# Both relation passes gather their first 64 tiles from the layer's input rows; the sums by relation are multiplied by the weights afterwards

## The edit

Tiles 0 to 63 of both relation passes are gathered from a new small table `tab_raw`, which holds the 128 floats of each node that enter the layer, and not from the table of 1024 columns. These 64 gathers are issued by GpSimd as soon as the raw rows are stored, while the table of products is made; the rows stay in spare SBUF (`raw_low`, `raw_pick`, `raw_rest`). In rounds 1 to 11 six such tiles a round are worked off between the quads: VectorE builds a one-hot of 1024 columns (relation and target), TensorE sums the raw rows by relation and target (two products of 512 columns), VectorE copies the sum to SBUF, TensorE multiplies it by the eight weights (eight products of 128 columns into one sum), and VectorE adds it to `acc`. Gathered rounds thus begin at round 1.

The stage that made the first table (`dense(1, ...)`) is gone. `sum_block` now first makes normalised rows for all 50 blocks in 13 steps and stores them raw, then does the 50 products of 1024 columns. For the second pass, 8 products are placed among the last round's quads and 42 behind them. Keys for the one-hot are made at the start of the first attention pass, and `pick`, whose space the raw rows use, is made again behind the last gather of the typed pass.

```diff
+RAW_AT = (0, 2, 5, 7, 10, 12)
+RAW_ROUNDS = ROUNDS - 2
+RAW = RAW_ROUNDS * len(RAW_AT)
...
+        tab_raw = {n: nc.dram_tensor(f"tab_raw{n}", (NP, D), f32).ap() for n in (1, 2)}
...
+        def quads_before(n):
+
+            return rounds_before(n) * SLOT_QUADS
...
-                gather_round(pool, n, table, width, used, before, q, False)
+            with pool.Fori(0, ROUNDS - 1 - first_round(n)) as q:
+                gather_round(pool, n, table, width, used, before, q + first_round(n), False)
             gather_round(pool, n, table, width, used, before, ROUNDS - 1, True)
...
+                raw_rest = tmp("raw_rest", [P, 3 * RAW_ROUNDS, P])
+                y, hid, hid_t = (raw_rest[:, m * 2 * BODY:(m + 1) * 2 * BODY, :]
+                                 .rearrange("p (n b) c -> p n b c", n=2) for m in range(3))
+                raw_low = low_rows[:, NP - 2 * RAW_ROUNDS * P:NP].rearrange("p (t c) -> p t c", c=P)
+                raw_pick = pick_words[:, 0:RAW_ROUNDS * P].rearrange("p (t c) -> p t c", c=P)
...
+                raw_hot, raw_sum, raw_got = stage[:, 0, :], stage[:, 1, :], stage[:, 2, 0:D]
...
                 def pe_rounds(pe, n):
-                    with pe.Fori(0, LAST) as q:
+                    with pe.Fori(0, LAST - first_round(n)) as q:
                         for j in range(SLOT_QUADS):
-                            pe_quad(pe, n, q, j)
+                            pe_quad(pe, n, q + first_round(n), j)
+                            if first_round(n) and j - 3 in RAW_AT:
+                                pe_raw_message(pe, n, q, RAW_AT.index(j - 3))
+                            if first_round(n) and j - 1 in RAW_AT:
+                                pe_raw_sum(pe, n, q, RAW_AT.index(j - 1))
 
                 def dve_rounds(dve, n):
-                    with dve.Fori(0, LAST) as q:
+                    with dve.Fori(0, LAST - first_round(n)) as q:
                         for j in range(-1, SLOT_QUADS):
                             if j + 1 < SLOT_QUADS:
-                                dve_build(dve, n, q, j + 1)
+                                dve_build(dve, n, q + first_round(n), j + 1)
+                            if first_round(n) and j - 2 in RAW_AT:
+                                dve_raw_empty(dve, n, q, RAW_AT.index(j - 2))
+                            if first_round(n) and j in RAW_AT:
+                                dve_raw_hot(dve, n, q, RAW_AT.index(j))
                             if j >= 0:
-                                dve_add(dve, n, q, j)
+                                dve_add(dve, n, q + first_round(n), j)
+                            if first_round(n) and j - 3 in RAW_AT:
+                                dve_raw_add(dve, n, q, RAW_AT.index(j - 3), j)
...
+                def dve_raw_hot(dve, n, q, r):
+
+                    dve.wait_ge(raw["summed"], nth_raw(n, q, r) + 1)
+                    dve.wait_ge(raw_in, n * SLOTS * 16)
+                    region, at = raw_slot(q, r)
+                    nc.vector.tensor_copy(raw_got, region[:, bass.ds(at, 1), :].rearrange("p o c -> p (o c)"))
+                    key = raw_key[:, bass.ds(q * len(RAW_AT) + r, 1), :].rearrange("p o r -> p (o r)")
+                    nc.vector.tensor_tensor(raw_hot.rearrange("p (r c) -> p r c", r=R),
+                                            iota_ps.unsqueeze(1).to_broadcast([P, R, P]),
+                                            key.unsqueeze(2).to_broadcast([P, R, P]),
+                                            ALU.is_equal).then_inc(raw["hot"], 1)
+
+                def pe_raw_sum(pe, n, q, r):
+
+                    pe.wait_ge(raw["hot"], nth_raw(n, q, r) + 1)
+                    pe.wait_ge(raw["emptied"], nth_raw(n, q, r) + 1)
+                    for lo in range(0, R * D, 512):
+                        last = nc.tensor.matmul(hot_ps[:, lo:lo + 512], raw_got, raw_hot[:, lo:lo + 512], start=True,
+                                                stop=True)
+                    last.then_inc(raw["summed"], 1)
+
+                def dve_raw_empty(dve, n, q, r):
+
+                    dve.wait_ge(raw["summed"], nth_raw(n, q, r) + 2)
+                    dve.wait_ge(raw["multiplied"], nth_raw(n, q, r) + 1)
+                    nc.vector.tensor_copy(raw_sum, hot_ps).then_inc(raw["emptied"], 1)
+
+                def pe_raw_message(pe, n, q, r):
+
+                    pe.wait_ge(raw["emptied"], nth_raw(n, q, r) + 2)
+                    pe.wait_ge(raw["added"], nth_raw(n, q, r) + 1)
+                    for m in range(R):
+                        last = nc.tensor.matmul(msg_ps, w_rel[n - 1][:, m * D:(m + 1) * D],
+                                                raw_sum[:, m * P:(m + 1) * P], start=m == 0, stop=m == R - 1)
+                    last.then_inc(raw["multiplied"], 1)
+
+                def dve_raw_add(dve, n, q, r, j):
+
+                    _, first = nc.values_load_multi_w_load_instructions(
+                        base_row[0:1, bass.ds(q * len(RAW_AT) + r, 1)], engines=(mybir.EngineType.DVE,), min_val=0,
+                        max_val=N, skip_runtime_bounds_check_because="base_row is the minimum of a node's number and N")
+                    dve.wait_ge(raw["multiplied"], nth_raw(n, q, r) + 2)
+                    dve.wait_ge(added, quads_before(n) * QT + 2 * QT + ((q + 1) * SLOT_QUADS + j + 1) * QT)
+                    at = acc[:, bass.ds(first[0], P)]
+                    nc.vector.tensor_tensor(at, at, msg_ps, ALU.add).then_inc(raw["added"], 1)
+                    dve.wait_ge(raw["added"], nth_raw(n, q, r) + 2)
+                    settle(dve)
+
+                def pool_raw(pool, n):
+
+                    for m, landed in enumerate(raw_stored):
+                        pool.wait_ge(landed, 16 * n * len(range(m, NBODY, 2)))
+                        settle(pool)
+                    if n == 1:
+                        pool.wait_ge(w["back"], nth(1, NBODY))
+                    else:
+                        pool.wait_ge(raw["hot"], RAW)
+                    settle(pool)
+                    for t in range(SLOTS):
+                        region, at = raw_slot(t // len(RAW_AT), t % len(RAW_AT))
+                        nc.gpsimd.indirect_dma_start(
+                            out=region[:, at, :], out_offset=None, in_=tab_raw[n][:, :],
+                            in_offset=bass.IndirectOffsetOnAxis(ap=idx_src[:, t:t + 1], axis=0),
+                        ).then_inc(raw_in, 16)
 
...
+                def pe_wide(pe, n, m):
+                    if n == 1:
+                        pe.wait_ge(w["hidden"], nth(1, m // BODY + 1))
+                    else:
+                        pe.wait_ge(two["finished"], m // BODY + 1)
+                    if n > 1 or m >= 2:
+                        pe.wait_ge(wide["emptied_act"], (n - 1) * NB + m - 1)
+                        pe.wait_ge(wide["emptied_dve"], (n - 1) * NB + m - 1)
+                    for lo in range(0, R * D, 512):
+                        last = nc.tensor.matmul(wide_ps(n, m)[:, lo:lo + 512], acc[:, m * P:(m + 1) * P],
+                                                w_rel[n - 1][:, lo:lo + 512], start=True, stop=True)
+                    last.then_inc(wide["multiplied"], 1)
...
+                def sp_raw(sp, n, i):
+                    if n == 1:
+                        sp.wait_ge(w["normed"], nth(1, i + 1))
+                    else:
+                        sp.wait_ge(two["copied"], i + 1)
+                    sp.dma_start(raw_of[n][:, i * BODY:i * BODY + blocks_of(i), :],
+                                 hid[:, i % 2, 0:blocks_of(i), :]).then_inc(raw_stored[i % 2], 16)
...
+                def act_finish2(act, i):
+                    quad_done(act, 1, i + LAG if i + LAG < SLOT_QUADS else SLOT_QUADS - 1)
+                    nc.scalar.activation(acc[:, cols_of(i)], acc[:, cols_of(i)],
+                                         ACT.Relu).then_inc(two["finished"], 1)
+
+                def pe_turn2(pe, i):
+                    pe.wait_ge(two["finished"], i + 1)
+                    if i == 0:
+                        pe.wait_ge(raw["added"], 1 + RAW)
+                    else:
+                        pe.wait_ge(two["copied"], i)
+                        last = nc.tensor.transpose(raw_ps(i)[:, k * P:(k + 1) * P], acc[:, m * P:(m + 1) * P],
+                                                   ident[:, :])
+                    last.then_inc(two["turned"], 1)
+
+                def act_copy2(act, i):
+                    act.wait_ge(two["turned"], i + 1)
+                    raw_slot_free(act, 2, i)
+                    nc.scalar.copy(flat_of(hid, i), raw_ps(i)).then_inc(two["copied"], 1)
...
+                def pe_turn1(pe, i):
+                    if i >= 1:
+                        pe.wait_ge(one["divided"], i)
+                    for k in range(blocks_of(i)):
+                        m = i * BODY + k
+                        last = nc.tensor.matmul(den_ps(i)[:, k * H:(k + 1) * H], den[:, m * P:(m + 1) * P],
```

(170 more changed lines are left out.)

262 lines of the change are left out of this document (153 added, 109 removed).

## What the kernel has to compute

```python
x = x + gat0(h, ...)                         # attention, 4 heads
h = relu(layernorm(x))
# relation layer, twice: x = relu(agg + x @ SW + b)
xt = einsum('nd,rde->rne', x, W)             # W: 8 x 128 x 128
agg = segment_sum(xt[rel, src], dst)
...
x = x + relation_layers(h, ...)
h = relu(layernorm(x));  x = x + typed_layer(h, ...)   # 2 edge types
h = relu(layernorm(x));  x = x + gat3(h, ...)
```

## Where the time went without the edit

| | value |
|---|---|
| time, median of 3 runs (range) | 5741.85 us (5741.14 to 5744.06) |
| the profiled execution's own time | 5740.39 us |
| its span | 5738.5 us |
| busy share of PE, PEld, DVE, ACT, POOL | 53, 41, 50, 14, 69% |
| first relation table, from the end of the attention layer to the first gather | 1243.8 to 1414.6 us |
| gathers of the two relation passes | 1414.6 to 3486.9 us |
| first gather of the pass after them | 3531.6 us |
| 1550 to 2200 us, inside the first pass: busy PE, DVE, POOL | 252.51, 236.68, 491.02 of 650 us |
| mean granted TensorE clock in that stretch | 0.57 |
| the same clock at 1280 to 1408 us, the making of the first table | 1.00 |

### Profiler output for the unedited kernel

How to read it: one execution, slowest core, us unless ns; L and a number is a source line. 1 busy time by engine, 2 the same in 40 slices (tenths; PEclk the granted TensorE clock), 3 DMA queues, 4 the chain that set the end, 5 groups by cost and what they waited for, 6 DMA issues and landing times. The chain is left out here.

```text
span 5738.5 us, 103900 instructions
## 1 busy us (share of the span) xinstructions
PE 3026.3 (53%) x15482; PEld 2374.8 (41%) x15483; DVE 2857.6 (50%) x9679; ACT 817.2 (14%) x1685; POOL 3949.1 (69%) x4098
## 2 busy tenths in 40 slices
PE   3666666667333333653333335333333556666667
PEld 2444445444333333433333334333333434445555
DVE  5777777765333333433333335333333546565656
ACT  3222222214000000110000003000000322222220
POOL 3777777721777777657777775777777577777772
PEclk8777777779555655775565657655656655555555
DMA  3222222214222222432222222222222211111111
GB/s 91 54 54 54 53 54 53 54 34 176 56 56 56 56 56 56 154 118 56 56 56 56 56 55 84 56 56 56 56 56 56 52 30 30 30 30 30 30 30 34
DMA packets 283259, 334.74 MB, mean 58 GB/s; under 512 B 163225, under 2 KB 202343, under 8 KB 282663
## 3 DMA queue, kind: packets, MB, share of 16 engines
q0 software_dynamic: 130816, 244.32, 18.1%
q1 hardware_dynamic: 142646, 83.05, 4.7%
q10 hardware_dynamic: 9216, 2.38, 0.2%
HBM read 259.48 MB, written 67.79 MB: 57 GB/s over the span
## 5 line engine op out<-in xcount | busy, mean ns | idle before, releaser
L819 PE MATMUL ps<-s_mat,rows 128*128 128x128 f32 x4992 | 1156.3, 422 | 1777.2 <-DMA rows<-tab_rel,idx_slot 1170.3
L652 POOL DMA_INDIRECT rows<-tab_gat,idx_slot x1664 | 1653.8, 994 | 625.2 <-issue 572.3
L652 POOL DMA_INDIRECT rows<-tab_rel,idx_slot x1616 | 1524.7, 944 | 770.5 <-issue 764.4
L819 PEld LDWEIGHTS ps<-s_mat,rows 128*128 128x128 f32 x4992 | 1063.5, 322 | 1874.2 <-issue 1771.9
L833 DVE TENSOR_TENSOR acc<-acc,ps 128x128 f32 x2496 | 720.0, 288 | 1847.3 <-PE ps L819 1479.3
L652 POOL DMA_INDIRECT rows<-tab_typ,idx_slot x808 | 762.4, 944 | 290.0 <-issue 288.5
L1487 ACT ACTIVATE g_dist<-ps,neg_p 128x512 f32<-128x512 f32 x416 | 285.8, 687 | 1462.8 <-PE ps L1432 1397.5
L826 DVE TENSOR_TENSOR s_mat<-ps,dst_rel 128x512 f32<-128x512 f32 x624 | 423.3, 684 | 40.0 <-ACT acc L948 28.4
L739 PE MATMUL ps<-s_mat,g_weighted 128*128 128x128 f32 x1792 | 439.2, 422 | 0.0
L739 PEld LDWEIGHTS ps<-s_mat,g_weighted 128*128 128x128 f32 x1792 | 376.2, 310 | 94.0 <-issue 94.0
L702 DVE TENSOR_SCALAR s_mat<-iota,dst_rel 128x128 f32<-128x128 f32 x1600 | 364.3, 290 | 0.0
(11 more groups left out here) (201 smaller groups left out, 2972.2 us busy)
## 6 DMA issues: line engine op xcount, KB each, us to landing
rows<-tab_rel ACTq DMA_DIRECT2D x3072, 0.5 KB
rows<-tab_rel SPq DMA_DIRECT2D x3072, 0.5 KB
rows<-tab_gat,idx_slot POOLq DMA_INDIRECT x1664
rows<-tab_rel,idx_slot POOLq DMA_INDIRECT x1616
tab_rel<-p_stage SPq DMA_DIRECT2D x50, 512.0 KB
tab_rel<-s_stage SPq DMA_DIRECT2D x50, 512.0 KB, 3.0
rows<-tab_typ SPq DMA_DIRECT2D x1536, 0.5 KB
rows<-tab_typ ACTq DMA_DIRECT2D x1536, 0.5 KB
```

Of the source, the lines that this page charges most:

```text
L652: nc.gpsimd.indirect_dma_start(out=rows[:, j, 0:width], out_offset=None, in_=table[:, :], in_offset=bass.IndirectOffsetOnAxis(ap=idx_slot[ ...
L819: last = nc.tensor.matmul(ps[:, j % 2, k * P:(k + 1) * P], rows[:, j * QT + k, 0:D], s_mat[:, j % 2, k, :], start=True, stop=True)
```

## Forecast, written ahead of the run

GpSimd's gathers, one every 1.25 us, were taken to set the pace of the relation passes. Two rounds saved (-155 us), table stage +5, gap between passes +42: -108 us, so 5634 us, range 5590 to 5680.

## Measured

Run time went down by 1.6%.

| | before | after |
|---|---|---|
| time, median of 4 runs (range) | 5742.11 us (5741.14 to 5744.06) | 5651.14 us (5644.12 to 5655.42) |
| ratio, 95% interval | | 0.984 [0.9823, 0.9857] |
| span of the profiled execution | 5738.5 us | 5642.3 us |

What follows compares the result with a forecast made beforehand.

Steps and rivals of the forecast that it cites:

- the stage ahead of pass 1: Making of the first table: 78 us of steps plus 98 us of products, 176 us, 5 longer than before.
- Removed rounds: Both relation passes: one round of 62 gathers less in each, 2 x 77.4 = 155 us saved.
- Work in the rounds: Relation rounds: with six raw tiles TensorE needs about 55 us at full clock, VectorE about 48, both under 77.4.
- The feared course: Relation rounds: TensorE stays at half clock, rounds stretch to 90 us, 277 us more, near 5910 us; chance of slower 0.09.
- The wait ahead of pass 2: GpSimd's gap between the relation passes: grows from 56 to about 98 us, 42 more.
- The late products: Between the passes: 42 wide products left over, 1.8 to 2 us each, 76 to 84 us beside the raw gathers.
- The 13 steps: Start of the first table's making: steps like the later tail's, 6.3 us apart, priced at about 6 us or 78 us.

## Afterwards

### Why the forecast held, and which terms were off

**Main cause.** GpSimd's gathers set the pace of both relation passes, at 1.25 us each, and the change takes one round of 62 of them off that chain in each pass: the first to the last gather of a pass went from 1007.6 to 930.3 us, twice 77.3 us. Of these 155 us the two table stages took 58 back: 15.5 us ahead of pass 1 and 42.6 us ahead of pass 2. That leaves the 96 us between the two traces, 91 us in the medians (5742.1 to 5651.1 us; 108 were forecast). Of the 17 us by which the forecast missed, 10.5 lie in the stage ahead of pass 1, and some 5 in the distance of the traces from the medians, as the profiled execution was the fastest of its four.

**Removed rounds: right.** 155 us were forecast, 154.7 measured.

**Work in the rounds: right.** The forecast said that six raw tiles a round would bring TensorE, at full clock, to 55 us and VectorE to 48 us of a 77.4 us round, both below GpSimd's pace. The trace has 50 us, at a granted clock of 0.80, and 45 us. The feared course was TensorE at half clock with the rounds stretched to 90 us; it didn't come. The granted clock in the rounds rose from 0.57 to 0.80 with the added work, and the pace of the gathers stayed at 1.25 us. With all work on the raw tiles left out the kernel took 5659.6 us, 88 us under its own before, so the work costs nothing that can be measured.

**The wait ahead of pass 2: right in sum, in part by luck.** 98 us were forecast, 99.5 measured. The terms given for it, raw rows whole 12 us after the last gather and then 80 us of gathers or 76 to 84 us of products, come to 92 to 96 us; the rest of the 98 had no term. The raw gathers take the 80 us foreseen, but their rows were whole 19.6 us after the last gather and not 12, and that error fell on the side of the unnamed rest. The late products were priced at 76 to 84 us; their stores were issued in 72.5. The forecast had priced the stores of a table at 279 GB/s. The trace has 354 GB/s in that stretch, raw gathers included, with TensorE busy for 71.17 of 72 us. Without the raw gathers the DMA engines moved 306 GB/s there and the same stores took 72.4 us, so TensorE and not the transfers bounds them. The wait has two bounds that end nearly together. With the raw gathers of pass 2 left out it was still 96.6 us, and the time didn't fall. With the products put back into the last round the raw rows came later and the wait grew to 141.2 us, the time by 42 us. With pass 2 wholly as before it was 59 us.

**The stage ahead of pass 1: the step that failed.** It was to grow by 5 us, to 176; it grew by 15.5, to 186.3. The 13 steps had been priced at 6 us, from steps 6.3 us apart in the kernel before, where blocks are finished behind the second relation pass (the tail). They take 7.48 us, so that the wide products begin about 94 us into the stage and not 78. The products then took about 92 us up to the first gather, 1.69 us for each, and not the 98 forecast (50 at 1.8 us are 90, the stores at 279 GB/s 94); by luck this hid part of the error. The cause is an order in TensorE's queue that the tail doesn't have: the products of the denominators (1.87 us) and the transposes of the next numerators (1.11 us) are queued behind the transposes that wait for ScalarE, and VectorE and ScalarE wait for them in turn. With the turning put one step ahead the step fell to 3.99 us, the stage to 149.3 us and the kernel to 5622.9 us, 125 us under its before. The raw gathers have no part in the length of this stage: with them and the raw stores left out it took 186.3 us too. That kernel, which kept only the rebuilt stage, was 22.8 us slower than before.

**A term the forecast left out.** It had nothing for the second making of `pick`. The gap in which GpSimd does it, ahead of the last attention layer, is 39.6 us and was 34.4. VectorE's operations last as long there as GpSimd's two beside them (lines in the last section), and the gap is 39.3 us in the kernel with the rebuilt stage alone as well; no run leaves the making of `pick` out, so the 5.2 us are not shown to come from it alone.

The Trainium skill, page "DMA: Bandwidth & Descriptors", section "SWDGE vs HWDGE vs iDMA", states that transfers issued from GpSimd and those issued from SyncE or ScalarE feed different queues inside each DMA engine, between which the engine goes in turn. This case's traces fit that, though they don't show the queues themselves: the last 43 stores of the second table took 72.5 us with raw gathers beside them (354 GB/s, DMA share 0.94) and 72.4 us without (306 GB/s, 0.74), and the raw gathers started every 1.25 us, as gathers do in the rounds at 56 GB/s.

**What stays open.** The first attention layer ended between 1242 and 1254 us in the eight traces. The keys that the change builds at its start don't explain it: VectorE waits another 16.33 us for gathered rows behind them. That spread blurs the split of the gain between the passes by times: with pass 1 alone changed the kernel was 51.5 us faster. Counted from the end of the attention layer to the last gather of pass 1 the gain is 61.3 us in that kernel's trace and 61.8 in the changed kernel's, which leaves about 35 for pass 2.

### What to carry to other kernels

When one engine's issue rate sets the pace, work that other engines can do in their idle time can be free, as the work on the raw tiles was here, but the operations moved off its chain must find a stretch in which that engine waits for something else. Price that stretch by both of its ends, since taking away one bound leaves the other: here gathers and products ended within 3 us of each other. A new software pipeline isn't priced by the step of an old one; look at which work stands behind a wait in an engine's queue.

### What the runs showed of the hardware

The length of an indirect gather on POOL didn't depend on how busy the DMA engines were. In the trace after, 64 raw gathers ran beside the stores of the first table (DMA share 0.90):

```profile
L968 POOL DMA_INDIRECT s_raw_rest<-tab_raw,idx_src x31 | 29.2, 943 | 9.4 <-issue 9.4
```

They took 943 ns each (the line has 31 of them, the other 33 took 943 to 944), as the gathers in the rounds before did at a DMA share of 0.22. The Trainium skill, page "Perfetto Trace Analysis", section "DMA Instruction — SWDGE (GPSIMD)", says that such an interval ends when the descriptors are written and not when the data has moved; the equal 943 ns agree with it.

TensorE's granted clock, a mean over its two levels of 1.2 and 2.4 GHz, rose from 0.57 to 0.80 in the rounds when the work on the raw tiles was put between the quads, and was back at 0.57 when that work was left out. In the same stretches the mean record of a quad's 128-column products (two records to a product) went from 428 ns (429 with the raw work left out) to 357 ns.

```profile
L856 PE MATMUL ps<-s_mat,rows 128*128 128x128 f32 x1208 | 227.6, 357 | 253.2 <-DMA rows<-tab_rel,idx_slot 182.0 <-DVE s_mat L863 56.2 <-DVE acc L870 12.1
```

While GpSimd made `pick` again, short operations of VectorE took as long as GpSimd's. In the trace after, two that take 0.17 and 0.16 us in the next step took 3.93 and 3.48 us, and each ended within 0.03 us of GpSimd's operation beside it:

```profile
4440.46 3.93 DVE L1185 TENSOR_SCALAR s_rstd<-s_mv 128x4 f32<-128x4 f32 x1
4440.83 3.54 POOL L1431 MEMSET pick_words<- 128x4096 bf16 x1
4444.51 3.83 POOL L1433 TENSOR_SCALAR_AFFINE_SELECT pick_words<-pick_words 128x4096 bf16<-128x4096 bf16 x1
4444.88 3.48 DVE L1198 SCALAR_TENSOR_TENSOR s_shift<-s_mv,s_rstd 128x4 f32<-128x4 f32 x1
...
4452.12 0.17 DVE L1185 TENSOR_SCALAR s_rstd<-s_mv 128x4 f32<-128x4 f32 x1
...
4453.00 0.16 DVE L1198 SCALAR_TENSOR_TENSOR s_shift<-s_mv,s_rstd 128x4 f32<-128x4 f32 x1
```
